# Four attention loops written out over the query blocks, and the output products spread over four rounds

## The chip, the cores and the metric

The kernel runs on one core of a Trainium2 chip. The metric is the device time of one execution in microseconds (us); less is better. A core has five engines with an instruction stream each: PE (matrix products), ACT (activations), DVE (vector), POOL (GpSimd) and SP, which here issues all transfers. They run on their own and wait for each other at semaphores.

## The reference, cut to what matters

Two graph layers on 4096 nodes of 512 features. The first (softmax over a sum of two logits under an adjacency matrix) isn't touched by the change. The second is multi-head attention with 8 heads of 64 under the same adjacency matrix:

```python
keys = jnp.einsum('nj,hjk->hnk', node_matrix, Wks)
queries = jnp.einsum('nj,hjk->hnk', node_matrix, Wqs)
values = jnp.einsum('nj,hjk->hnk', node_matrix, Wvs)
atts = jnp.einsum('hqk,hmk->hqm', queries, keys) / key_dim ** 0.5
atts = atts - 1e+16 * (1.0 - adj)[None, :, :]
atts = jax.nn.softmax(atts, axis=-1)
return jnp.einsum('hqm,hmk,hko->qo', atts, values, Wo)
```

Its result is added to the input of the layer.

## The kernel before

The kernel runs its stages one after the other; the last one, the attention of the second layer, takes the stretch from about 1005 us to the end. Only this stage is changed.

**Blocks, pairs, steps.** The 4096 queries are cut into 8 blocks of 512 (`NB`, index `qb`). In a block come 4 pairs of heads (`PAIRS`, index `r`), and in a pair 32 tiles of 128 keys (`NT`, index `kt`): 128 steps a block (`STEPS`), k = 32 r + kt. A step passes through the engines like this:

1. PE, `scores` (L1255): keys times queries, 6 matmuls, into one of three score buffers in PSUM (`SB = 3`).
2. ACT, `exps` (L692): the exponential, in place.
3. DVE, `masks` (L1055): times the 0/1 mask, into one of four `prob` buffers (`PB = 4`) in SBUF.
4. PE, `values` (L1291): values times prob, 4 matmuls, accumulated over the pair. POOL (L509 for the first two tiles of a pair, L513 for the rest) adds the same prob into `pool_sum`, for the denominators.

**Own steps.** For the nine tiles of `OWN` the way is another, so that POOL has fewer tiles to add. PE adds a large negative number where there is no edge (`block_out`, L1269, 4 matmuls), ACT takes the exponential twice (L691 into `own_prob`, which `values` reads, and L692 in place), and DVE adds the second into `own_sum` (L1005, or L1002 for the first of a pair). The other 23 tiles are `SHARED`: POOL makes 22 additions a pair. In the first pair of a block ACT also turns the mask of each own tile over, four steps ahead (`flip`, L676).

**End of a pair.** At the second step of the next pair (`JOIN` = 1) DVE waits for POOL's last addition and adds `pool_sum` to `own_sum` (L1012). PE makes the denominators from it (L1300), DVE inverts and divides (L1019, L1025), ACT and DVE split the result into high and low parts (L671 at kt 16, L1029 at kt 17). POOL may begin the next pair's sum only after the join.

**Output products.** The four output products of a block (`output`, L1275, 12 matmuls each, one for each 128 queries) are made during the first pair of the next block; DVE adds the layer's input (`add_x1`, L1034) and SP stores.

**What sets the order.** A list `ring` says which step or output takes which place; place number modulo 3 is the score buffer. All engines walk the same list. PE takes it in rounds of two places (`TOGETHER = 2`): both places' scores (or output), then `block_out` if the second place holds an own step, then the values of the steps of the round before. Hence an own step must stand second in its round. Before a place PE waits until the buffer of three places earlier has been read (`slot_free`): for a score by its DVE operation, for an output by `add_x1`. In block 0 the outputs' places stay empty, since there is no block before.

**Loops.** Block 0 is written out, and blocks 1 to 7 are a hardware loop on PE, ACT and DVE; on POOL all eight are a loop. SP has its own loop over blocks.

Of the kernel before, what the change touches and what calls it, by code (L numbers as in the profile page):

```python
# [40 lines left out]
NT = N // P  # L41
# [3 lines left out]
NB = N // BLK  # L45
# [17 lines left out]
PB = 4  # L63
OB = 2

OWN = (5, 9, 11, 15, 19, 21, 25, 29, 31)
SHARED = [k for k in range(N // P) if k not in OWN]
BLOCKED = -2.0 ** 120
KB = 1024
# [2 lines left out]
def graph_layers(nc, x, adj, w0, a_dst, wk, wq, wv, wo, out):  # L72
    ctx = ExitStack()
    with ctx:
# [145 lines left out]

        CONSTS = 8 + len(OWN)

# [5 lines left out]
        def shared_place(k):  # L228

            return k // NT * len(SHARED) + SHARED.index(k % NT)  # L230

        def own_place(k):
            return k // NT * len(OWN) + OWN.index(k % NT)

# [4 lines left out]
        def own_tile(place):  # L239
            return place // len(OWN) * NT + OWN[place % len(OWN)]  # L240

        assert len(SHARED) * PAIRS % PB == 0 and len(OWN) * PAIRS % OB == 0 and all(k % 2 for k in OWN)

# [1 line left out]

        LEAD = 4
        JOIN, SUM_UP, INVERT, DIVIDE, HIGH, LOW = 1, 3, (6, 8, 10, 13), 14, 16, 17
        after = {20: (0, 1), 27: (2, 3)}
        ring = []
        for k in range(STEPS):  # L250
            ring.append(("scores", k))
            for r in after.get(k, ()):
                ring.append(("output", r))
        TOGETHER = 2
        assert len(ring) % SB == 0 and len(ring) % TOGETHER == 0

        def projected(g, idx, s):

            if idx < PAIRS:
                return keys[:, s, idx, bass.ds(g * BLK, BLK)]  # L260
            return qst[:, idx - PAIRS, s, :]
# [199 lines left out]
        @block.gpsimd  # L461
        def _(pool):
            nc.gpsimd.memset(identf[:, :], 0.0).then_inc(zeroed, 1)
            nc.gpsimd.memset(identb[:, :], 0.0).then_inc(zeroed, 1)
            nc.gpsimd.memset(onesf[:, :], 1.0).then_inc(consts_ready, 1)
            nc.gpsimd.memset(eps_c, EPS).then_inc(consts_ready, 1)
            nc.gpsimd.memset(esplit[:, :, 2, :], 0.0).then_inc(e_zero, 1)
            nc.gpsimd.memset(vscale[:, :], 1.0).then_inc(zeroed, 1)
            pool.wait_ge(zeroed, 3)
            for kt in OWN:  # L470
                nc.gpsimd.memset(vscale[:, kt:kt + 1], float(EDGE_BYTE)).then_inc(consts_ready, 1)
            for m in (identf, identb):
                nc.gpsimd.affine_select(out=m[:, :], in_=m[:, :], compare_op=ALU.not_equal, fill=1.0, base=0,
                                        pattern=[[-1, P]], channel_multiplier=1).then_inc(consts_ready, 1)

            pool.wait_ge(w_abs, 4)
            nc.gpsimd.partition_all_reduce(wmax_all, wmax, P, RMAX).then_inc(w_max, 1)
            for m in range(4):  # L480
                pool.wait_ge(w_hi, m + 1)
                nc.gpsimd.tensor_tensor(wsplit[:, m, 1, :], wf[:, m, :], wsplit[:, m, 0, :], ALU.subtract).then_inc(w_lo, 1)


            pool.wait_ge(ext_done, 3)
            nc.gpsimd.partition_all_reduce(ext_all[:, :], ext[:, :], P, RMAX).then_inc(ext_all_done, 1)


            pool.sem_inc(d_sq, 4)
            with pool.Fori(0, NB) as g:  # L490
                for idx in range(8):
                    pool.wait_ge(d_hi, g * 8 + idx + 1)
                    pool.wait_ge(d_nrm, g * 8 + idx + 1)
                    high = projected(g, idx, 0)
                    nc.gpsimd.tensor_tensor(sq[:, idx % 2, :], high, high, ALU.mult).then_inc(d_sq, 1)  # L495
            pool.wait_ge(d_nm2, 2)
            nc.gpsimd.partition_all_reduce(nm2_all, nm2, P, RMAX).then_inc(d_nm2_all, 1)


            pool.sem_inc(pool_added, POOL_ADDS)  # L500
            with pool.Fori(0, NB) as qb:
                for r in range(PAIRS):
                    pair = PAIRS * qb + r
                    for n in range(1, len(SHARED)):
                        k = r * NT + SHARED[n]
                        pool.wait_ge(p_masked, STEPS * (qb + 1) + k + 1)
                        if n == 1:
                            pool.wait_ge(sums_joined, pair + 1)
                            nc.gpsimd.tensor_tensor(pool_sum, prob[:, (shared_place(k) - 1) % PB, :, :],  # L509
                                                    prob[:, shared_place(k) % PB, :, :], ALU.add).then_inc(pool_added, 1)  # L510
                        else:
                            pool.wait_ge(pool_added, POOL_ADDS * (pair + 1) + n - 1)
                            nc.gpsimd.tensor_tensor(pool_sum, pool_sum, prob[:, shared_place(k) % PB, :, :], ALU.add).then_inc(pool_added, 1)  # L513
# [3 lines left out]
        def _(act):  # L517
# [160 lines left out]
            def exps(qb, first):  # L678
                for at, (kind, k) in enumerate(ring):
                    if kind == "output":  # L680
                        continue
                    if k + LEAD in OWN:
                        flip(qb, k + LEAD)
                    act.wait_ge(s_ready, STEPS * (qb + 1) + k + 1)
                    sc = score[at % SB][:, :, :]
                    if k % NT in OWN:
                        place = own_place(k)
                        used = own_tile(place - OB)
                        if place >= OB or not first:
                            act.wait_ge(pv_done, PB + STEPS * qb + used + 1)  # L690
                        nc.scalar.activation(own_prob[place % OB], sc, ACT.Exp, bias=neg_shift, scale=alpha).then_inc(own_exp, 1)  # L691
                    nc.scalar.activation(sc, sc, ACT.Exp, bias=neg_shift, scale=alpha).then_inc(s_exp, 1)  # L692
                    if k % NT == 1 and k > NT:
                        copy_attention(qb, k // NT - 1, first)
                    elif k == 1 and not first:
                        copy_attention(qb - 1, PAIRS - 1)
                    if k % NT == HIGH and k > NT:
                        attention_high(qb, k // NT - 1)
                    elif k == HIGH and not first:
                        attention_high(qb - 1, PAIRS - 1)  # L700

            exps(0, True)
            with act.Fori(1, NB) as qb:
                exps(qb, False)
            copy_attention(NB - 1, PAIRS - 1)
            attention_high(NB - 1, PAIRS - 1)
# [3 lines left out]
        def _(dve):  # L710
# [356 lines left out]
                            attention_low(*done)  # L1067

            masks(0, True)
            with dve.Fori(1, NB) as qb:  # L1070
                masks(qb, False)
            join(NB - 1, PAIRS - 1)
            for j in range(TB):
# [8 lines left out]
        def _(pe):  # L1082
# [248 lines left out]
            def attention(qb, first):  # L1331

                for at in range(0, len(ring), TOGETHER):
                    for a in range(at, at + TOGETHER):
                        slot_free(qb, first, a)
                        place(qb, first, a)
                    if ring[at + 1][0] == "scores" and ring[at + 1][1] % NT in OWN:
                        block_out(qb, ring[at + 1][1], (at + 1) % SB)
                    for a in range(at - TOGETHER, at):
                        gather(qb, first, a)  # L1340

            attention(0, True)
            with pe.Fori(1, NB) as qb:
                attention(qb, False)
            for at in range(-TOGETHER, 0):
                values(NB - 1, ring[at][1])
# [28 lines left out]
```

## Time and profile before

| | |
|---|---|
| median of 3 runs | 2972.14 us (2971.12 to 2974.49) |
| profiled execution, own time | 2975.23 us |
| its span | 2973.4 us |
| PE busy | 2864.4 us (96%) |
| DVE / ACT / POOL busy | 65% / 63% / 59% |
| a block of the loop, start to start | 242.1 us |
| transfers in the last stage | 0.07 of the engines' time |

The span is the profiled execution from its first to its last instruction. In rows of the timeline, a line gives start, duration, engine, line, operation, output and input, how many instructions are merged, and in brackets how long the engine had been idle before and what released it. The chain is the path followed back from the last instruction; "issue" in it is time in which an engine waited for nothing that the profile shows, and a q behind the engine's name is its instruction sequencer.

### The profile page before, as it was taken

What the parts mean: (1) busy time and instruction counts of PE and PEld (TensorE: products, weight loads), DVE (VectorE), ACT (ScalarE), POOL (GpSimd) and SP (SyncE); (2) the same over time, 40 slices, a digit from 0 to 9 for tenths busy, and PEclk for the clock granted to TensorE, in tenths of its full rate; (3) what the DMA queues carried; (4) which work ended last, traced back from release to release, by engine and by line L of the source; (5) the groups of instructions that cost most, each with busy time, mean ns of one, the idle gap of its engine ahead of it and who ended that gap; (6) DMA issues with size and microseconds to landing.
All of it is one profiled execution on the core that took longest, in us unless ns stands there. A gap on an engine that the chain in (4) does not pass through costs nothing.

```text
span 2973.4 us, 51819 instructions
## 1 busy us (share of the span) xinstructions
PE 2864.4 (96%) x17712; PEld 1090.9 (37%) x17728; DVE 1918.5 (65%) x2154; ACT 1860.6 (63%) x1800; POOL 1746.2 (59%) x796
## 2 busy tenths in 40 slices
PE   7879999998999799999999999999999999999998
PEld 3435555554444323333333333333333333333332
DVE  7883333333444377768767867776776876786776
ACT  2442222222222388878878877887887887887785
POOL 0200000000222389879978988897987997898886
PEclk9989999999999999999999999999999999999999
DMA  7236656552000100100010010010010001001000
GB/s 215 78 108 220 198 185 199 185 191 86 29 29 32 68 4 5 43 26 5 26 41 8 17 42 13 8 41 26 5 44 26 5 26 41 8 12 44 19 1 22
DMA packets 95145, 176.64 MB, mean 59 GB/s; under 512 B 27728, under 2 KB 44112, under 8 KB 93904
## 3 DMA queue, kind: packets, MB, share of 16 engines
q1 hardware_dynamic: 94928, 173.83, 18.0%
q8 instruction: 126, 2.06, 0.3%
q14 instruction: 91, 0.75, 0.1%
HBM read 127.14 MB, written 46.66 MB: 58 GB/s over the span
## 4 chain that ended last, share of the span: by engine, by line
PE 88%; DVE 4%; issue 3%; ACT 2%; DMA 1%; POOL 0%; SPq 0%; DVEq 0%; ACTq 0%; POOLq 0%
PE bank L1291 29%; PE score L1255 23%; PE score L1140 15%; PE score L1219 6%; PE score L1269 5%; PE score L1207 3%; PE score L1275 3%; PE score L1111 2%; ACT score L692 1%; DVE work L1055 1%; PE score L1125 1%; PE bank L1125 1%; PE bank L1300 1%; DVE nodes L852 1%; DVE wide L856 1%
## 5 line engine op out<-in xcount | busy, mean ns | idle before, releaser
L513 POOL TENSOR_TENSOR work<-work 128x1024 f32<-128x1024 f32 x672 | 1584.6, 2358 | 157.6 <-DVE work L1055 108.6
L692 ACT ACTIVATE score<-score,small 128x1024 f32<-128x1024 f32 x1024 | 1186.6, 1175 | 287.4 <-PE score L1255 267.9
L1055 DVE TENSOR_TENSOR work<-score,wide 128x1024 f32<-128x1024 f32 x736 | 884.8, 1220 | 181.9 <-ACT score L692 153.8
L1255 PE MATMUL score<-wide 64*128 64x512 f16 x6144 | 759.6, 378 | 35.9 <-DVE work L1055 29.5
L1291 PE MATMUL bank<-work,nodes 128*64 128x512 f32 x2944 | 731.0, 601 | 0.6 <-DVE work L1055 0.4
L495 POOL TENSOR_TENSOR wide<-wide 128x512 bf16 (+1 forms) x64 | 66.5, 1040 | 769.5 <-issue 575.8
L1255 PEld LDWEIGHTS score<-wide 64*128 64x128 f16 x6144 | 254.6, 94 | 701.8 <-DVE work L1055 222.9
L1140 PE MATMUL score<-wide,work 128*128 128x512 f16 x2048 | 487.1, 378 | 13.3 <-DVE wide L856 13.3
L1005 DVE SCALAR_TENSOR_TENSOR work<-score,work 128x1024 f32<-128x1024 f32 x256 | 313.4, 1224 | 232.9 <-ACT score L692 232.9
L691 ACT ACTIVATE wide<-score,small 128x1024 f32<-128x1024 f32 x288 | 346.8, 1204 | 70.8 <-PE score L1269 50.7
L1291 PE MATMUL bank<-wide,nodes 128*64 128x512 f32 x1152 | 297.0, 594 | 0.0
L1291 PEld LDWEIGHTS bank<-work,nodes 128*64 128x64 f32 x2944 | 187.9, 136 | 280.0 <-issue 208.4
L780 DVE TENSOR_SCALAR work<-work 128x1024 bf16<-128x1024 f32 x128 | 88.0, 693 | 270.6 <-PE bank L1125 188.9
L1219 PE MATMUL score<-wide,work 128*128 128x512 f16 x768 | 176.2, 383 | 5.0 <-POOL wide L495 4.2
L565 ACT ACTIVATE work<-score 128x1024 fp8e4<-128x1024 bf16 x64 | 65.4, 1025 | 183.9 <-PE score L1125 179.1
L1269 PE MATMUL score<-wide,work 128*64 128x512 fp8e4 x1152 | 179.2, 391 | 0.0
L1141 PE MATMUL score<-work 128*128 128x24 f16 x1024 | 178.7, 175 | 0.0
L565 ACT ACTIVATE work<-bank 128x1024 fp8e4<-128x1024 bf16 x64 | 65.4, 1026 | 179.9 <-PE bank L1125 179.9
L1140 PEld LDWEIGHTS score<-wide,work 128*128 128x128 fp8e4 x2048 | 128.9, 96 | 123.4 <-issue 13.5
L509 POOL TENSOR_TENSOR work<-work 128x1024 f32<-128x1024 f32 x32 | 75.3, 2355 | 116.4 <-DVE work L1012 102.8
L1141 PEld LDWEIGHTS score<-work 128*128 128x128 fp8e4 x1024 | 98.0, 96 | 123.6 <-issue 1.9
L1291 PEld LDWEIGHTS bank<-wide,nodes 128*64 128x64 f32 x1152 | 81.5, 137 | 164.2 <-issue 164.2
(114 smaller groups left out, 1775.7 us busy)
## 6 DMA issues: line engine op xcount, KB each, us to landing
work<-in_adj_dram SPq DMA_DIRECT2D x128, 512.0 KB, 4.4
adjt_dram<-work SPq DMA_DIRECT2D x32, 512.0 KB, 5.2
wide<-adjt_dram SPq DMA_DIRECT2D x32, 512.0 KB, 3.5
nodes<-in_x_dram SPq DMA_DIRECT2D x8, 1024.0 KB, 12.7
work<-in_x_dram SPq DMA_DIRECT2D x32, 256.0 KB, 3.8
x_dram<-nodes SPq DMA_DIRECT2D x32, 256.0 KB, 4.1
q_dram<-wide SPq DMA_DIRECT2D x32, 256.0 KB, 2.0
wide<-q_dram SPq DMA_DIRECT2D x32, 256.0 KB, 2.6
```

What stands on the lines that cost most here:

```text
L513: nc.gpsimd.tensor_tensor(pool_sum, pool_sum, prob[:, shared_place(k) % PB, :, :], ALU.add).then_inc(pool_added, 1)
L565: nc.scalar.activation(adjt[:, u, c * CW:(c + 1) * CW], bank[4 + c].bitcast(BF16), ACT.Copy, saturate=False).then_inc(c_adjt, 1)
L691: nc.scalar.activation(own_prob[place % OB], sc, ACT.Exp, bias=neg_shift, scale=alpha).then_inc(own_exp, 1)
L692: nc.scalar.activation(sc, sc, ACT.Exp, bias=neg_shift, scale=alpha).then_inc(s_exp, 1)
L1005: nc.vector.scalar_tensor_tensor(out=own_sum, in0=sc, scalar=float(EDGE_BYTE), in1=own_sum, op0=ALU.mult, op1=ALU.add).then_inc(p_masked, 1)
L1055: nc.vector.tensor_tensor(prob[:, place % PB, :, :].rearrange("p h (t n) -> p h t n", t=TB), score[at % SB][:, :, :].rearrange("p h (t n) ...
L1140: nc.tensor.matmul(bank[u], w, emx_parts[:, k, s, :], start=first and s == 0, stop=last_k and s == parts - 1)
L1141: return nc.tensor.matmul(bank[2 + u][:, 0:3 * H], w, e_parts[:, k, :, :].rearrange("p s h -> p (s h)"), start=first, stop=last_k)
L1219: last = nc.tensor.matmul(bank[4 + idx % 2], w[:, ws, c, pair * P:(pair + 1) * P], htd[:, u, hs, c, :], start=n == 0, stop=n == len(PRODUC ...
L1255: last = nc.tensor.matmul(score[buf][:, e, :], keys[rows, ks, r, kt * P:(kt + 1) * P], qs[r][rows, s, :], start=n == 0, stop=n == 2 and kt ...
L1269: last = nc.tensor.matmul(score[buf][cols, e, :], blocker[:, cols], mask_float[:, :, kt, :], start=False, stop=True)
L1291: last = nc.tensor.matmul(bank[6][e * HD:(e + 1) * HD, :], nodes[:, kt, (2 * r + e) * HD:(2 * r + e + 1) * HD], p[:, e, :], start=kt == 0, ...
```

## The change

It has three parts. The loops over `qb` of PE, ACT, DVE and POOL become Python loops, so that each block's instructions are written out one behind another, with constants where registers stood; SP keeps its loop. The outputs move from two places of two (behind steps 20 and 27) to four places of one (behind steps 20, 22, 26 and 28). With them the parity of the places changes, and so the own tile 21 becomes 17: an own step must still stand second in its round, which a new assertion checks.

```diff
-OWN = (5, 9, 11, 15, 19, 21, 25, 29, 31)
+OWN = (5, 9, 11, 15, 17, 19, 25, 29, 31)
...
-        after = {20: (0, 1), 27: (2, 3)}
+        after = {20: 0, 22: 1, 26: 2, 28: 3}
         ring = []
         for k in range(STEPS):
             ring.append(("scores", k))
-            for r in after.get(k, ()):
-                ring.append(("output", r))
+            if k in after:
+                ring.append(("output", after[k]))
         TOGETHER = 2
         assert len(ring) % SB == 0 and len(ring) % TOGETHER == 0
+        assert all(at % TOGETHER == 1 for at, (kind, k) in enumerate(ring) if kind == "scores" and k % NT in OWN)
...
-            with pool.Fori(0, NB) as qb:
+            for qb in range(NB):
...
-            with act.Fori(1, NB) as qb:
+            for qb in range(1, NB):
...
-            with dve.Fori(1, NB) as qb:
+            for qb in range(1, NB):
...
-            with pe.Fori(1, NB) as qb:
+            for qb in range(1, NB):
```

On PE, in the first pair of a block of the loop, from step 20 to step 30, this stands before (L1255 scores, L1275 an output, L1269 the blocking of an own step, L1291 values, two matmuls a row; the REGISTER_ALU rows compute what to wait for):

```order
L1255 MATMUL score<-wide 128x512 x6
L1308 REGISTER_ALU
L1275 MATMUL score<-work 128x512 x12
L1291 MATMUL bank<-work,nodes 64x512 x2
L1285 REGISTER_ALU
L1291 MATMUL bank<-wide,nodes 64x512 x2
L1308 REGISTER_ALU
L1275 MATMUL score<-work 128x512 x12
L1308 REGISTER_ALU
L1255 MATMUL score<-wide 128x512 x6
L1264 REGISTER_ALU
L1269 MATMUL score<-wide,work 64x512 x4
```

The second pair of products stands together further on, with the values of steps 26 and 27 behind it. Now the same place reads, with every line number one higher:

```order
L1256 MATMUL score<-wide 128x512 x6
L1276 MATMUL score<-work 128x512 x12
L1292 MATMUL bank<-work,nodes 64x512 x2
L1292 MATMUL bank<-wide,nodes 64x512 x2
L1256 MATMUL score<-wide 128x512 x12
L1292 MATMUL bank<-work,nodes 64x512 x2
L1276 MATMUL score<-work 128x512 x12
L1256 MATMUL score<-wide 128x512 x6
L1292 MATMUL bank<-work,nodes 64x512 x4
L1256 MATMUL score<-wide 128x512 x12
```

Two whole score steps (21 and 22) have moved in between the first product and the second, and the register instructions are gone.

On DVE, from step 15 of a pair to the join in the next (L1055 the mask of a shared step, L1005 an own step, L1029 the low part, L1012 the join), the order before was this:

```order
L1005 SCALAR_TENSOR_TENSOR work<-score,work 128x1024 [waits p_masked,s_exp]
L1055 TENSOR_TENSOR work<-score,wide 128x1024 [waits pool_added,pv_done,s_exp] x2
L1029 TENSOR_TENSOR work<-bank,work 128x512 [waits ot_high]
L1055 TENSOR_TENSOR work<-score,wide 128x1024 [waits pool_added,pv_done,s_exp]
L1005 SCALAR_TENSOR_TENSOR work<-score,work 128x1024 [waits p_masked,s_exp]
L1055 TENSOR_TENSOR work<-score,wide 128x1024 [waits pool_added,pv_done,s_exp]
L1005 SCALAR_TENSOR_TENSOR work<-score,work 128x1024 [waits p_masked,s_exp]
L1055 TENSOR_TENSOR work<-score,wide 128x1024 [waits pool_added,pv_done,s_exp] x3
L1005 SCALAR_TENSOR_TENSOR work<-score,work 128x1024 [waits p_masked,s_exp]
```

Now it is this, again with line numbers one higher:

```order
L1006 SCALAR_TENSOR_TENSOR work<-score,work 128x1024 [waits p_masked,s_exp]
L1056 TENSOR_TENSOR work<-score,wide 128x1024 [waits pool_added,pv_done,s_exp]
L1006 SCALAR_TENSOR_TENSOR work<-score,work 128x1024 [waits p_masked,s_exp]
L1030 TENSOR_TENSOR work<-bank,work 128x512 [waits ot_high]
L1056 TENSOR_TENSOR work<-score,wide 128x1024 [waits pool_added,pv_done,s_exp]
L1006 SCALAR_TENSOR_TENSOR work<-score,work 128x1024 [waits p_masked,s_exp]
L1056 TENSOR_TENSOR work<-score,wide 128x1024 [waits pool_added,pv_done,s_exp] x5
L1006 SCALAR_TENSOR_TENSOR work<-score,work 128x1024 [waits p_masked,s_exp]
```

Three own steps (15, 17, 19) now alternate with single shared ones, and five shared steps (20 to 24) follow in a row; POOL has one addition to make for each shared step.

## Rows read from the trace of the kernel before

**Rows 1.** The page's busy times, shares of the span and instruction counts.

```profile
PE 2864.4 (96%) x17712; PEld 1090.9 (37%) x17728; DVE 1918.5 (65%) x2154; ACT 1860.6 (63%) x1800; POOL 1746.2 (59%) x796
```

**Rows 2.** The chain: start, us, what; four of the 32 denominator products.

```profile
1204.29 0.86 PE bank L1300 x4
1261.20 0.86 PE bank L1300 x4
...
1444.55 0.86 PE bank L1300 x4
...
2713.85 0.86 PE bank L1300 x4
```

**Rows 3.** The chain at the end of block 1, where DVE's loop jumps back.

```profile
1492.01 0.06 DVEq L1070
1492.08 3.08 issue
```

**Rows 4.** PE's timeline, first pair of block 4, steps 12 to 31.

```profile
1757.12 1.47 PE L1255 MATMUL score<-wide 64*128 64x512 f16 x12
...
1760.39 1.47 PE L1255 MATMUL score<-wide 64*128 64x512 f16 x12
...
1764.06 1.47 PE L1255 MATMUL score<-wide 64*128 64x512 f16 x12
...
1771.00 0.82 PE L1255 MATMUL score<-wide 64*128 64x512 f16 x6
...
1776.32 2.76 PE L1275 MATMUL score<-work 128*128 128x512 f16 x12
...
1784.19 0.82 PE L1255 MATMUL score<-wide 64*128 64x512 f16 x6 [0.54 <-DVE work L1005]
1785.32 0.82 PE L1255 MATMUL score<-wide 64*128 64x512 f16 x6 [0.31 <-DVE work L1055]
...
1802.21 0.82 PE L1255 MATMUL score<-wide 64*128 64x512 f16 x6 [0.67 <-DVE work L1055]
...
1805.24 1.47 PE L1255 MATMUL score<-wide 64*128 64x512 f16 x12
```

**Rows 5.** POOL's timeline, around the ends of two pairs and through a third.

```profile
1199.65 2.35 POOL L509 TENSOR_TENSOR work<-work 128x1024 f32<-128x1024 f32 x1 [2.73 <-DVE work L1012]
...
1257.00 2.35 POOL L509 TENSOR_TENSOR work<-work 128x1024 f32<-128x1024 f32 x1 [3.32 <-DVE work L1012]
...
1870.17 34.08 POOL L513 TENSOR_TENSOR work<-work 128x1024 f32<-128x1024 f32 x14
1904.79 16.97 POOL L513 TENSOR_TENSOR work<-work 128x1024 f32<-128x1024 f32 x7 [0.53 <-DVE work L1055]
1924.52 2.36 POOL L509 TENSOR_TENSOR work<-work 128x1024 f32<-128x1024 f32 x1 [2.76 <-DVE work L1012]
```

**Rows 6.** DVE's timeline, the same pair: masks of steps 18 and 20, the join.

```profile
1896.12 1.21 DVE L1055 TENSOR_TENSOR work<-score,wide 128x1024 f32<-128x1024 f32 x1
...
1899.73 1.22 DVE L1055 TENSOR_TENSOR work<-score,wide 128x1024 f32<-128x1024 f32 x1
...
1923.23 1.21 DVE L1012 TENSOR_TENSOR work<-work 128x1024 f32<-128x1024 f32 x1
```

**Rows 7.** ACT's timeline, the same pair: an own step's two exponentials (step 19).

```profile
1896.04 1.21 ACT L691 ACTIVATE wide<-score,small 128x1024 f32<-128x1024 f32 x1
1897.15 2.46 ACT L692 ACTIVATE score<-score,small 128x1024 f32<-128x1024 f32 x2
```

**Rows 8.** PE's timeline, first pair of block 0: step 20, and the next pair's start.

```profile
1055.49 0.82 PE L1255 MATMUL score<-wide 64*128 64x512 f16 x6
...
1080.46 1.47 PE L1255 MATMUL score<-wide 64*128 64x512 f16 x12
```

**Rows 9.** The timeline behind the last block, POOL's last additions and the join.

```profile
2929.68 16.96 POOL L513 TENSOR_TENSOR work<-work 128x1024 f32<-128x1024 f32 x7 [0.54 <-DVE work L1055]
...
2946.74 1.23 DVE L1012 TENSOR_TENSOR work<-work 128x1024 f32<-128x1024 f32 x1 [0.97 <-POOL work L513]
```

## The prediction

> **What bounds the kernel now.** I read the busy line of the page first: PE is busy 96% of the span, every other engine 65% or less [rows 1]. So only time in which PE stands still in the last stage can be won, and anything that the change does to DVE, ACT or POOL counts only where PE comes to wait for it. Then PE's timeline through a block, to get the price of a round [rows 4]. A round of two shared steps takes 1760.39 - 1757.12 = 3.27 us, a round whose second step is an own one 1764.06 - 1760.39 = 3.67 us. The denominators' four matmuls take 0.86 us in the chain [rows 2]; the values of one step are four matmuls of the same shape, so I take 0.86 for them too. A pair of 7 shared rounds, 9 own rounds and the denominators is then 22.89 + 33.03 + 0.86 = 56.78 us, with no gap. That sets a scale for the two places where time is lost: the end of a block, and the outputs.
>
> **Part 1: the loops written out.** From one block's first denominators to the next block's are (2713.85 - 1261.20) / 6 = 242.11 us; of this 1444.55 - 1261.20 = 183.35 lie in the same block [rows 2]. The last pair of a block up to the next block's first therefore takes 58.76 us. Where block 0, which is written out, runs into the loop, the same stretch is 1261.20 - 1204.29 = 56.91 us [rows 2], only 0.13 over the 56.78. The difference, 1.85 us, happens at the 6 jumps back: 11.1 us. The chain shows what it is: DVE executes the loop's branch, and then 3.08 us pass in which it waits for nothing the profile shows [rows 3]; the mask of the new block's first step comes late, and PE's fourth step waits for that buffer. Written out, there is no branch, so I book -11.1 us. It could be down to -12 if the 0.13 at each block's start also shrinks with the register instructions gone, and I see no way to less than -10 except the rivals below.
>
> The Trainium skill (Advanced Engine Details and Errata, Control Flow Timing) gives a compare-and-branch as about 108 ns. By that figure six jumps would cost 0.65 us and this part would be worth almost nothing. The row above shows 3.08 us behind the branch instruction, so the measurement decides; what the page times can at most be the instruction itself (0.06 us here) and not what follows it.
>
> **Part 2: the outputs in four rounds.** Before, steps 16 to 31 of the first pair with all four outputs last 1805.24 - 1764.06 = 41.18 us [rows 4]. PE waits in it three times for a buffer: 0.54 and 0.31 us at steps 24 and 25, 0.67 us at step 31. The cause is the same each time: two outputs side by side leave the rounds around them with one score or none, and the chain score, exponential, mask (about 2.6 us) isn't covered any more.
>
> The new rounds, priced from the same rows: a round of one score, one output and two steps' values is 1776.32 - 1771.00 = 5.32. Leaving out one step's values takes 0.86 off a round. So: steps (16, 17) and (18, 19), both own rounds now, 7.34; (20, output 0) 5.32; (21, 22) with one step's values 2.41; (output 1, 23) 5.32; (24, 25) own, one step's values 2.81; (26, output 2) 5.32; (27, 28) 2.41; (output 3, 29), own, 5.32 + 0.40 = 5.72; (30, 31) own, 2.81. Sum 39.46, which is 1.72 less than before. Following the chain through these rounds, every buffer is asked for 0.2 us or more after its mask can be ready, with two exceptions that are just even: output 0's place, which is three behind step 18, and the fourth step of the next pair, which needs the second next pair's first mask. I allow 0.1 for them: 1.6 per block, 7 blocks have outputs, -11.3 us. Bounds: the three waits alone are 1.52, and if the moved own step gave a wait of 0.6 somewhere here it would be 1.1, so -8 to -12.
>
> Block 0 has the empty places. From its step 20 to the next pair PE takes 1080.46 - 1055.49 = 24.97 us [rows 8]. There the chain of 2.6 us is what counts, since two of three buffers turn over. Following it with the same rounds I find waits of about 0.1, 0.85, 0.4, 0.5 and 0.5 us, some 2.3 in place of about 3. I book -0.8 us, between +1 and -2.
>
> **Part 3: own tile 17 in place of 21.** PE's work is the same (nine own rounds a pair). What changes is who is late. ACT has one exponential more ahead of step 18: from the first of an own step to the second are 1897.15 - 1896.04 = 1.11 us [rows 7]. The mask of step 18 began at 1896.12 [rows 6]; it now begins 1.1 later and is done at 1898.45. PE asks for that buffer at step 21, which has become 0.40 later: by the rounds at 1898.74. So it holds, by 0.3 us, and ACT recovers in its next gap.
>
> POOL is the closer call. It makes 14 additions in 34.08 us, one each (34.08 - 2.35) / 13 = 2.44 [rows 5]. A shared round brings two additions, 4.88 against PE's 3.27, so it falls behind by 1.6; an own round brings one, and it catches up by 1.2. The triple 15, 17, 19 lets POOL run dry: it starts the addition of step 20 only when its mask is there, 1899.73 + 1.22 + 0.40 = 1901.35 [rows 6]. From about 1901.45 nine additions are left (20 to 24, 26, 27, 28, 30): the last ends at 1901.45 + 8 x 2.44 + 2.35 = 1923.3. Before it ended at 1904.79 + 16.97 = 1921.76 [rows 5]. DVE reaches the join at 1923.23 [rows 6]: 1.5 us of spare time have become about -0.1 to -0.2. Queued behind the join on DVE are the masks of the next pair's steps 2 and 3, and PE waits for the first of them at its step 5. How much it can bear is seen at block 0's end: there the join came 57.35 - 56.78 = 0.57 us late (1199.65 to 1257.00 [rows 5]), and PE lost 0.13. So 0.44 us are free, and this part costs nothing at the 23 joins that follow a pair without outputs, as POOL runs dry again in each pair and the lag isn't handed on.
>
> At the very end nothing hides it. The last join waits for POOL, 0.97 us, and all that follows waits for the join [rows 9]. POOL's last addition comes 1.5 us later: +1.5 us.
>
> **Sum.** -11.1 - 11.3 - 0.8 + 1.5 = -21.7 us. The profiled execution took 2975.2 by its own time (span 2973.4), 3 above the median of the runs, 2972.1. So 2953.5 for a profiled execution and 2950 for the median; I expect no other effect of the profile on the difference.
>
> **The rivals.**
>
> *The join stalls PE (ends on the other side).* Place: the second step of each pair that follows one without outputs, 23 times. If POOL is later than I find, PE loses what is over 0.44 us: 23 us for each full microsecond. My lateness is 0.1 to 0.2, so there are 0.25 to 0.35 in hand, from sums of a dozen roundings. With 0.7 in its place the loss is 6 us and the time 2956; from 1.38 on (21.7 / 23 = 0.94 over) the kernel is slower, 2972 and more. For it: POOL is occupied 22 x 2.44 = 53.7 of 56.8 us of a pair. Against it: it never carries a lag over a pair's end, and the additions are alike to 0.01 us. Chance 0.12, a sixth of it beyond the point.
>
> *The stall isn't the jump's but the stream's.* Straight code seven times as long could have to be waited for too. If each block still lost its 1.85, part 1 falls away: 2961. If every pair of blocks 1 to 7 lost it, 27 x 1.85 = 50 us come on top of a gain of 10.6: about 3011; it decides from 0.4 us a pair. Against it: block 0 is straight code on PE, ACT and DVE, and its pairs take 56.78 as well; within the loop the 183 us between jumps hold only the outputs' waits. Chance 0.08, of which 0.02 for slower.
>
> The Trainium skill (Runtime: NRT & Kernel Launch, Instruction fetch mechanics) has it that a taken branch out of the fetched window must wait for its target, while straight code is fetched ahead, mostly hidden. The chain's 3.08 us behind the branch agree; for a stream of this length no run here shows it yet.
>
> *The outputs' gain doesn't come.* The waits only move, to the two even places or into ACT's flips, which now stand at steps 11, 13 and 15 together. ACT's own round with a flip is about 3.8 against 3.67, so a small lag is possible. Then -11.1 + 1.5 and half of part 2: 2956; with none of it 2962. Chance 0.06.
>
> *My forecast*, all three parts as above, 2945 to 2956: 0.74.
>
> **How the numbers follow.** Likeliest 2950. Range 2945 to 2959: the lower end takes -12 twice, -2 for block 0 and +0.5 at the tail, the upper end the weaker halves of the join and output rivals; beyond lie about 0.12 above and 0.05 below. A measurement of this kernel tells about 0.2% (6 us) from no change. Faster by more than that: 0.93. Within it 0.03 (a join lateness near 1.3, or part 1 and half of part 2 missing). Slower 0.04 (the two cases above).
>
> **What would show it.** Part 1: denominators of a block's last pair to the next block's first 56.9 us at all seven block ends, no 3 us of "issue" in DVE's chain. Part 2: 39.5 us from step 16 to the next pair, no wait of PE above 0.2 there. Part 3: POOL idle about 1.5 us less before its first addition of a pair and idle before the additions of steps 18 and 20 instead; DVE waits for POOL at the join 0.1 to 0.2 us; pairs still 56.78. Tail: the last join waits 2.5 us. I would be wrong if pairs are longer than 56.8 (join or stream), or if outputs show new waits.

## The result, and the profile after

The changed kernel takes 2955.6 us (median of 4 runs, 2953.1 to 2956.5), the kernel before 2972.1 on the same chip: ratio 0.9939 [0.9923, 0.9955], so 0.6% faster. The profiled execution took 2956.13 us (span 2954.3), before 2975.23 (span 2973.4): 19.1 less, where the medians say 16.5.

The busy line, as in [rows 1], is hardly different, PE has 19 us less to stand still in:

```profile
PE 2864.6 (97%) x17712; PEld 1090.0 (37%) x17728; DVE 1920.5 (65%) x2154; ACT 1852.1 (63%) x1800; POOL 1745.5 (59%) x796
```

PE's timeline at the denominators of the changed kernel. Between the first two rows lies a pair without outputs, between the second and the third the end of block 0, and between the last two the end of block 1:

```profile
1142.41 1.03 PE L1301 MATMUL bank<-work,onesf 128*64 128x512 f32 x4
1199.43 1.02 PE L1301 MATMUL bank<-work,onesf 128*64 128x512 f32 x4
1256.47 1.02 PE L1301 MATMUL bank<-work,onesf 128*64 128x512 f32 x4
...
1438.80 1.02 PE L1301 MATMUL bank<-work,onesf 128*64 128x512 f32 x4
1495.84 1.02 PE L1301 MATMUL bank<-work,onesf 128*64 128x512 f32 x4
```

The end of block 1 takes 1495.84 - 1438.80 = 57.04 us, where the ends with a jump took 58.49 to 59.03 before: the stall of [rows 3] is gone. But a pair without outputs takes 1199.43 - 1142.41 = 57.02 too, and that was 56.78 before. PE's timeline of the first pair of block 4, from step 16 to the next pair's start, answers to [rows 4]:

```profile
1753.71 1.47 PE L1256 MATMUL score<-wide 64*128 64x512 f16 x12
...
1761.05 0.82 PE L1256 MATMUL score<-wide 64*128 64x512 f16 x6
1761.81 2.76 PE L1276 MATMUL score<-work 128*128 128x512 f16 x12
...
1768.78 2.76 PE L1276 MATMUL score<-work 128*128 128x512 f16 x12
...
1793.17 1.47 PE L1256 MATMUL score<-wide 64*128 64x512 f16 x12
```

1793.17 - 1753.71 = 39.46 us, to the hundredth what the rounds add up to in the prediction, and no row there has a bracket, so PE waits for nothing. From denominators to denominators such a pair takes 68.26 instead of 69.79.

POOL's timeline and DVE's join behind a pair without outputs, which answer to [rows 5] and [rows 6], show who is late:

```profile
1138.44 2.35 POOL L510 TENSOR_TENSOR work<-work 128x1024 f32<-128x1024 f32 x1 [1.47 <-DVE work L1013]
1140.94 27.36 POOL L514 TENSOR_TENSOR work<-work 128x1024 f32<-128x1024 f32 x11
1168.71 2.36 POOL L514 TENSOR_TENSOR work<-work 128x1024 f32<-128x1024 f32 x1 [0.41 <-DVE work L1056]
1171.64 22.35 POOL L514 TENSOR_TENSOR work<-work 128x1024 f32<-128x1024 f32 x9 [0.57 <-DVE work L1056]
...
1194.09 1.23 DVE L1013 TENSOR_TENSOR work<-work 128x1024 f32<-128x1024 f32 x1 [0.58 <-POOL work L514]
```

Eleven additions in 27.36 us are (27.36 - 2.36) / 10 = 2.50 us apart, not 2.44 as in [rows 5]. POOL runs dry at steps 18 and 20 (0.41 and 0.57), as predicted, but then nine additions take 22.35, and DVE, which waited at no join but the last one before ([rows 6], [rows 9]), waits 0.58 us. The join starts 1.74 us behind the start of PE's round of steps 2 and 3 (1192.35 us). Before, this was 1.08, so the join is 0.66 us late. The chain of the whole execution now runs through this place; a piece of it (start, us, what):

```profile
1176.54 0.02 POOLq L513
1176.56 0.09 issue
1176.65 2.36 POOL work L514
...
1191.63 2.37 POOL work L514
...
1194.09 0.09 DVE work L1013
...
1195.24 1.23 DVE work L1056
1196.47 0.05 issue
1196.51 0.82 PE score L1256 x6
```

Nine additions, the join, the next mask, then PE's scores. Between two additions stands an instruction of POOL's sequencer of its own, L513, the wait for POOL's own previous addition. Before, in the loop, there was no such instruction: the lines of the additions' waits (L506, L512) held register instructions only.

The stage's start, where POOL's loop was entered, was not in the prediction. First the chain before, then POOL's timeline after:

```profile
1021.47 4.79 issue
1026.27 2.34 POOL work L509
...
1028.73 1.24 DVE work L1055
1029.96 0.05 issue
1030.01 0.82 PE score L1255 x6
```

```profile
1020.13 2.35 POOL L510 TENSOR_TENSOR work<-work 128x1024 f32<-128x1024 f32 x1 [6.93 <-DVE work L1056]
```

Before, POOL began its first addition 4.8 us after everything it needed was there. PE stood still for 3.64 us, and then worked at a granted clock of 0.72 from 1030 to 1036 us: eight value matmuls took 3.03 us in the chain, against 1.87 later. After, the first addition follows its mask without such a pause, and PE has no such wait. From the first score to the first denominators it was 84.95 us and is 78.53.

The end answers to [rows 9]. First PE before, then DVE and PE after, behind the last block:

```profile
2948.12 1.08 PE L1300 MATMUL bank<-work,onesf 128*64 128x512 f32 x4 [2.65 <-DVE work L1012]
```

```profile
2927.54 1.22 DVE L1013 TENSOR_TENSOR work<-work 128x1024 f32<-128x1024 f32 x1 [3.37 <-POOL work L514]
...
2928.91 1.98 PE L1301 MATMUL bank<-work,onesf 128*64 128x512 f32 x4 [4.88 <-DVE work L1013]
```

Added up in the profiles, from the stage's first score on:

| part | before | after | difference | predicted |
|---|---|---|---|---|
| start to first denominators | 84.95 | 78.53 | -6.4 | -0.8 |
| 6 block ends with a jump (mean) | 58.76 | 57.04 | -10.3 | -11.1 |
| block 0's end | 56.91 | 57.04 | +0.1 | 0 |
| 7 pairs with outputs | 69.79 | 68.26 | -10.8 | -11.3 |
| 16 other pairs (14 at 57.04, 2 at 57.3) | 56.78 | 57.04 | +4.7 | 0 |
| last steady denominators to the end | 76.21 | 78.56 | +2.35 | +1.5 |
| sum | | | -20.3 | -21.7 |

The stages ahead, which the change doesn't touch, were 1.2 us longer in this execution; in all the traces of this study the stage's first score lies between 1001.5 and 1008.5 us.

### The profile page after: what moved, and what is told of

Read it like the earlier page. It is cut to its first block, busy times and chain, and to the rows that moved or that the text cites. A ratio compares the mean times of both kernels' runs of the same rounds, so it can differ in the third digit from the quotient of the medians.

```text
span 2954.3 us, 47251 instructions
## 1 busy us (share of the span) xinstructions
PE 2864.6 (97%) x17712; PEld 1090.0 (37%) x17728; DVE 1920.5 (65%) x2154; ACT 1852.1 (63%) x1800; POOL 1745.5 (59%) x796
## 4 chain that ended last, share of the span: by engine, by line
PE 72%; POOL 16%; DVE 5%; issue 3%; ACT 2%; DMA 1%; SPq 0%; POOLq 0%; DVEq 0%; ACTq 0%
PE bank L1292 20%; PE score L1256 16%; POOL work L514 16%; PE score L1141 15%; PE score L1220 6%; PE score L1270 4%; PE score L1208 3%; PE score L1276 3%; DVE work L1056 2%; PE score L1112 2%; ACT score L693 1%; PE score L1126 1%; PE bank L1126 1%; PE bank L1301 1%; DVE nodes L853 1%
## 5 line engine op out<-in xcount | busy, mean ns | idle before, releaser
L514 POOL TENSOR_TENSOR work<-work 128x1024 f32<-128x1024 f32 x672 | 1584.0, 2357 | 186.9 <-DVE work L1056 103.4
L1256 PE MATMUL score<-wide 64*128 64x512 f16 x6144 | 761.2, 378 | 14.0 <-DVE work L1056 11.3
L651 ACT CAST wide<-score 128x512 f16<-128x512 f32 (+1 forms) x64 | 37.4, 585 | 145.6 <-PE score L1220 145.6
```

The costliest lines, as they stand in the source:

```text
L1256: last = nc.tensor.matmul(score[buf][:, e, :], keys[rows, ks, r, kt * P:(kt + 1) * P], qs[r][rows, s, :], start=n == 0, stop=n == 2 and kt ...
```

## The experiments

Times are medians of the runs. Ratios are against the kernel before on the same chip at the same time, which took 2974.6 us beside the first four variants and 2973.4 beside the next four; the last four are single runs, beside 2972.2 and 2972.8. "Pairs" are pairs without outputs, "ends" block ends between blocks of the loop, "first" pairs with outputs, all from denominators to denominators in the trace.

| kernel | us | ratio | pairs | ends | first |
|---|---|---|---|---|---|
| before | 2972.1 | | 56.78 | 58.5-59.0 | 69.79 |
| changed | 2955.6 | 0.9939 [0.9923, 0.9955] | 57.04 | 57.04 | 68.26 |
| loops_only | 2957.2 | 0.9942 [0.9925, 0.9959] | 56.78 | 56.82 | 69.53 |
| ring_only | 2967.9 | 0.9975 [0.9965, 0.9984] | 56.77 | 58.5-59.0 | 68.42 |
| own17_only | 2972.0 | 0.9990 [0.9980, 0.9999] | 56.77 | 58.5-58.9 | 69.09 |
| pool_only | 2970.6 | 0.9988 [0.9978, 0.9997] | 56.78 | 58.6-59.3 | 69.79 |
| pool_loop | 2954.3 | 0.9933 [0.9919, 0.9946] | 56.77 | 56.82 | 68.25 |
| waits_swapped | 2947.9 | 0.9913 [0.9899, 0.9926] | 56.77 | 56.82 | 68.25 |
| own23 | 2947.9 | 0.9911 [0.9896, 0.9926] | 56.77 | 56.83 | 68.25 |
| own23_swapped | 2945.3 | 0.9904 [0.9888, 0.9919] | 56.78 | 56.83 | 68.25 |
| dose | 2955.5 | one run | 57.04 | 57.04 | 68.25 |
| own23_dose | 2946.1 | one run | 56.77 | 56.83 | 68.26 |
| dose3 | 2967.8 | one run | 57.55 | 57.55 | 68.25 |
| dose6 | 2985.0 | one run | 58.30 | 58.30 | 68.26 |

### The parts alone

**loops_only** is the kernel before with the four loops written out:

```diff
-            with pool.Fori(0, NB) as qb:
+            for qb in range(NB):
-            with act.Fori(1, NB) as qb:
+            for qb in range(1, NB):
```

(and the same for DVE and PE).

> The kernel before with only the four loops written out; outputs at 20 and 27 and own tile 21 as before. Theory A (lateness of POOL at the join, made of the moved own tile and of POOL's additions being 2.50 us apart when written out against 2.44 in the loop): the block ends lose 1.85 us less at 6 places (-11.1), the stage's start 4 to 5 us less (POOL's loop entry), pairs without outputs stay at 56.78 us, since 22 x 0.06 = 1.3 us of lateness still fit into the 1.5 of spare time plus what PE can bear; the tail is up to 0.9 longer. About 2957. Rival B (any written-out code costs PE 0.26 us a pair, by its own fetching): pairs of 57.04 here too, about 2963.

**ring_only** is the kernel before with the new places of the outputs and own tile 17, loops kept.

> The kernel before with only the new places of the outputs and own tile 17 for 21; all loops kept. Theory A: the first pairs of blocks 1 to 7 are 1.5 us shorter each (-10.8), pairs without outputs 56.78 (POOL's additions 2.44 apart, join 0.1 to 0.2 late, which PE bears), tail +1.5, block ends still lose 1.85 at the jumps: about 2962. Rival C (the triple of own steps costs the 0.26 us through ACT and DVE, whatever POOL does): pairs of 57.04, about 2967.

**own17_only** is the kernel before with one line changed:

```diff
-OWN = (5, 9, 11, 15, 19, 21, 25, 29, 31)
+OWN = (5, 9, 11, 15, 17, 19, 25, 29, 31)
```

> The kernel before with only own tile 17 in place of 21 (loops kept, outputs at 20 and 27). Theory A: pairs without outputs 56.78, POOL's spare time at the join down from 1.5 to about -0.1, tail +1.5; about 2973.5, no difference that can be measured. Rival C: pairs 57.04, about 2979.

**pool_only** writes out POOL's loop alone.

> The kernel before with only POOL's loop written out. Theory A: the wait of 3.64 us at the stage's start goes (-4), block ends still lose 1.8 (DVE's jump), additions 2.50 apart but the join still in time, pairs 56.78, tail up to +0.9: about 2969. If the start's wait isn't POOL's loop entry, no change: 2972.

What was measured: with loops_only the stage is 17.5 us shorter: the six ends fall to 56.82, and the start loses its wait. pool_only separates these two: with POOL alone written out the start is already 6.1 us shorter (78.87 for 84.95), while the ends stay at 58.6 us and more, so the ends' stall is the jump of DVE, ACT or PE and the start's is POOL's loop. No run separates the three jumps; the chain names DVE's. In pool_only's chain the end of block 1 still shows the pause behind DVE's branch:

```profile
1484.69 0.06 DVEq L1070
1484.75 2.88 issue
1487.63 0.07 DVEq L1070
```

The new places and the own tile together shorten first pairs by 1.37 us, the own tile alone by 0.70. That half is no effect of the outputs' places: the 0.54 us of [rows 4] were a wait for the DVE operation of own step 21 (L1005), and step 21 is a shared step now. In own17_only PE's timeline through the first pair of block 4 has these two waits left, where [rows 4] have three larger ones:

```profile
1777.38 1.08 PE L1291 MATMUL bank<-work,nodes 128*64 128x512 f32 x4 [0.21 <-DVE work L1055]
1796.03 0.82 PE L1255 MATMUL score<-wide 64*128 64x512 f16 x6 [0.67 <-DVE work L1055]
```

And with loops kept, tile 17 costs no pair anything: 56.77 us in both. So neither part by itself lengthens the pairs. Only the two together do. Alone the loops win 17.5 us of the stage, and the new places with the own tile 10.4 (ring_only); together they win only 20.3.

The whole time of ring_only missed the 2962: it came 6.7 us under the 2974.6 beside it, and not 10. Its stage is 10.4 shorter, but begins at 1008.5 us where it began at 1005.6 before, which the edit doesn't touch. Differences of 2 or 3 us between whole times are therefore read from the stage. For own17_only the 0.70 us a first pair hadn't been expected.

### Who makes the pairs longer

Three theories stood. One: POOL's additions, 0.06 us further apart in written-out form, make the join late beyond what PE can bear. Two: PE's or DVE's longer stream. Three: the own tile's lateness alone. **pool_loop** is the changed kernel with POOL's loop back:

```diff
-            for qb in range(NB):
+            with pool.Fori(0, NB) as qb:
```

> The changed kernel with POOL's loop over blocks put back as a hardware loop (the other three stay written out). Theory A: additions 2.44 us apart again, join in time for PE, pairs without outputs 56.78 in place of 57.04 (-0.26 at 22 places) and no pair of 57.3; the stage's start loses its 4 us again; tail 1 us shorter. About 2952 to 2953. Rival B or C (the 0.26 are not POOL's): pairs stay 57.04 and the start's 4 us come on top: about 2960.

**waits_swapped** is the changed kernel with the two waits ahead of an addition in the other order:

```diff
+                        if n > 1:
+                            pool.wait_ge(pool_added, POOL_ADDS * (pair + 1) + n - 1)
                         pool.wait_ge(p_masked, STEPS * (qb + 1) + k + 1)
...
                         else:
-                            pool.wait_ge(pool_added, POOL_ADDS * (pair + 1) + n - 1)
```

> The changed kernel with the two waits ahead of each POOL addition (L514) in the other order: its own previous addition first, the masked tile second. The wait that is written second becomes an instruction of its own, the first rides on the addition. Theory A: additions 2.43 us apart, pairs 56.78, tail 0.5 us shorter, so 2949 to 2950. Rival B or C: additions 2.43 apart and pairs still 57.04, 2955.

**own23** is the changed kernel with tile 23 as own in place of 17:

```diff
-OWN = (5, 9, 11, 15, 17, 19, 25, 29, 31)
+OWN = (5, 9, 11, 15, 19, 23, 25, 29, 31)
```

> The changed kernel with own tile 23 in place of 17 (own 5, 9, 11, 15, 19, 23, 25, 29, 31), waits and all else as in the change. No five shared steps in a row any more. Theory A: POOL's last addition of a pair ends about 22 x 0.06 - 0.5 = 0.8 us later than in the kernel before, in time for the join; pairs 56.78, tail 1.5 us shorter: 2948. Rival B (written-out code itself): pairs 57.04, 2954. Rival C (the triple) gives 56.78 as well.

All three bring the pairs back to 56.77, each by another way, and their whole times lie within 1.4 us of the ones expected. POOL's timeline in the second pair of block 0, first of pool_loop, then of waits_swapped, then of own23:

```profile
1145.57 26.72 POOL L514 TENSOR_TENSOR work<-work 128x1024 f32<-128x1024 f32 x11
```

```profile
1136.30 26.73 POOL L515 TENSOR_TENSOR work<-work 128x1024 f32<-128x1024 f32 x11
```

```profile
1138.94 29.86 POOL L514 TENSOR_TENSOR work<-work 128x1024 f32<-128x1024 f32 x12
1169.24 12.35 POOL L514 TENSOR_TENSOR work<-work 128x1024 f32<-128x1024 f32 x5 [0.44 <-POOL work L514]
```

Eleven in 26.72 and 26.73 us are 2.44 apart, with the loop and with the waits swapped. own23 leaves them 2.50 apart, (29.86 - 2.36) / 11, and has short pairs all the same, since POOL never runs dry in such a pair: it works from the join on and is done in time. (The view of own23 ends at 1180 us and so shows five additions in its second row.) So it takes both: the slower additions and the place of the own tile. Theory two falls, since PE's and DVE's streams are those of the changed kernel in pool_loop and waits_swapped; theory three falls, since the place alone costs nothing in own17_only, pool_loop and waits_swapped.

Two more readings bear the theory out. In own17_only and pool_loop, tile 17 with POOL in its loop, DVE waits 0.16 to 0.20 us at the joins where the trace shows a wait: the 0.1 to 0.2 of the prediction. And what PE can bear can be read from join to denominators. In the changed kernel the next denominators start 5.34 us behind the start of the join (1199.43 - 1194.09), and so they do in dose3 and dose6 below, however late the join is. In own23, where DVE doesn't wait, it is 5.76 us. So PE bears 0.42 us, where the prediction had 0.44, and the join of the changed kernel is 0.42 + 0.26 = 0.68 us late. Three joins of own23 come 0.23 to 0.26 us late by the same measure (5.50 to 5.53), and the pairs still take 56.77 or 56.78.

What the order of the waits does is seen in what stands on each line. First the changed kernel, then waits_swapped, all instructions of the line:

```profile
L513 POOLq EVENT_SEMAPHORE  x672: 17/17/17, 1022.5 to 2925.0; - x168
```

```profile
L509 POOLq EVENT_SEMAPHORE  x672: 17/17/17, 1015.9 to 2911.5; - x168
```

The wait that is written last becomes an instruction of its own. On L513 that is the wait for the previous addition, which comes true only when that addition ends, so the instruction and the issue behind it follow each addition. On L509 of waits_swapped it is the wait for the mask, which is mostly true already. That it passes while the previous addition runs is inferred from the 2.44; no view shows it.

### The dose

If the join is at the limit in the changed kernel, any further lateness must come out one to one. So POOL gets small fills of a tile that this stage doesn't read, ahead of a pair's last addition: one in **dose** and, with tile 23, in **own23_dose**.

```diff
                             nc.gpsimd.tensor_tensor(pool_sum, pool_sum, prob[:, shared_place(k) % PB, :, :], ALU.add).then_inc(pool_added, 1)
+                        if n == len(SHARED) - 2:
+                            nc.gpsimd.memset(identf[:, :], 0.0).then_inc(zeroed, 1)
```

> The changed kernel with one small extra operation on POOL in each pair (a memset of 128 columns, ahead of the pair's last addition), an operation that nobody reads. Theory A: in the change PE already pays for each ns of POOL's lateness at the join, so every pair without outputs grows by just what the operation takes of POOL's time (0.1 to 0.3 us each, read from its row), 23 joins: pairs of 57.15 to 57.35, the whole 3 to 7 us longer. If the join isn't what PE waits for, pairs stay at 57.04.

> The same extra operation in the kernel with own tile 23 in place of 17. Theory A: here POOL has spare time at the join, and the operation costs the pairs nothing: 56.78 still; only the tail grows by it.

dose took 2955.5 us with pairs of 57.04, which its expectation names for the case that the join isn't what PE waits for, and own23_dose 2946.1 with 56.77 and no longer end. POOL's timeline in dose shows why neither says anything:

```profile
1649.96 19.86 POOL L514 TENSOR_TENSOR work<-work 128x1024 f32<-128x1024 f32 x8 [0.56 <-DVE work L1058]
1669.76 0.21 POOL L516 MEMSET identf<- 128x128 f32 x1
1669.97 2.35 POOL L514 TENSOR_TENSOR work<-work 128x1024 f32<-128x1024 f32 x1
```

The fill waits for nothing and lies in the 0.14 us that stand between two additions anyway. The last addition began 1669.97 - (1649.96 + 7 x 2.50) = 2.51 us after the one before it, as always: no dose was given. So three and six fills, each waiting for the one before:

```diff
+                        if n == len(SHARED) - 2:
+                            for again in range(3):
+                                pool.wait_ge(zeroed, 3 + 3 * pair + again)
+                                nc.gpsimd.memset(identf[:, :], 0.0).then_inc(zeroed, 1)
```

> The changed kernel, with three small fills of an unused tile on POOL before the last addition of each pair, each waiting for the one before, so that they can't all lie in the gap between two additions. Together they should push the last addition out by 0.7 to 1.0 us. If the pairs' 0.26 us too much is what the join's lateness leaves above a bearable 0.44, every further bit must come out one to one: pairs without outputs 57.7 to 58.1 us in place of 57.03, and the last join waits 0.7 to 1.0 longer. If the 0.26 comes from something else, such as PE's longer stream, the pairs stay at 57.03.

> As before with six fills in place of three: 1.6 to 2.1 us in all by the join's theory, and so pairs of 58.6 to 59.2 us, twice the step of the run with three. Pairs with outputs in them, behind whose join PE stands no closer, should grow as well, since their join comes late by the same. By the other theory, 57.03.

dose3 took 2967.8 us (one run; before 2972.8), dose6 2985.0. POOL's timeline, first of dose3, then of dose6:

```profile
1655.76 17.39 POOL L514 TENSOR_TENSOR work<-work 128x1024 f32<-128x1024 f32 x7 [0.43 <-POOL work L514]
1673.09 0.72 POOL L518 MEMSET identf<- 128x128 f32 x3
1673.78 2.36 POOL L514 TENSOR_TENSOR work<-work 128x1024 f32<-128x1024 f32 x1
```

```profile
1657.12 19.85 POOL L514 TENSOR_TENSOR work<-work 128x1024 f32<-128x1024 f32 x8 [0.56 <-DVE work L1060]
1676.91 1.51 POOL L518 MEMSET identf<- 128x128 f32 x6
1678.39 2.35 POOL L514 TENSOR_TENSOR work<-work 128x1024 f32<-128x1024 f32 x1
```

The last addition begins 1673.78 - (1655.76 + 6 x 2.50) = 3.02 us after the one before it, 0.52 later than the usual 2.50, and in dose6 1678.39 - (1657.12 + 7 x 2.50) = 3.77, 1.27 later. The pairs take 57.55 and 58.30 us: 0.51 and 1.26 more, and DVE's wait at the join grows from 0.6 to 1.1 and 1.9 us. The fills were smaller than I had expected, and so both pairs lie below the ranges named, but one to one holds to 0.02 us. One part of the expectation of dose6 missed: pairs with outputs stay at 68.25 and 68.26. Behind their outputs the join has time to spare.

### The best combination

**own23_swapped** is the changed kernel with tile 23 and the waits in the other order.

> Both: own tile 23 in place of 17 and POOL's two waits in the other order. Theory A: as own23, with the join earlier still and the tail 0.8 us shorter: 2947. It is what the theory points to as the best version.

It has the lowest median, 0.9904 of before [0.9888, 0.9919]; the intervals of own23 and waits_swapped overlap with it. Since the pairs are at 56.78 with either edit alone, what it wins over them lies at the very end. From the last denominators but one to the end it takes 76.7 us, own23 78.1 and waits_swapped 78.6. The last join waits little:

```profile
2916.09 1.23 DVE L1014 TENSOR_TENSOR work<-work 128x1024 f32<-128x1024 f32 x1 [0.67 <-POOL work L515]
2917.47 1.98 PE L1302 MATMUL bank<-work,onesf 128*64 128x512 f32 x4 [2.18 <-DVE work L1014]
```

## Why the prediction was right or wrong

The time came to 2955.6, within 2945 to 2959 and 5.6 above the likeliest value. Two terms held, one fell, one was missing. That the last two nearly cancel is luck: without the missing term's 5.7 us it would have been 2961, outside the range.

**Part 1, the jumps (-11.1): right.** With loops_only the ends are 56.82, so the jumps were worth 6 x (58.76 - 56.82) = 11.6 us, within the bounds given. In the changed kernel 1.3 of it is given back by the late join. Straight code showed no stall of its own on PE, ACT or DVE: in own23, all written out, every pair takes 56.77 or 56.78, so the rival of the stream fell. The pause of some 3 us is still there with POOL alone written out (pool_only) and gone with all four.

The Trainium skill (Advanced Engine Details and Errata, Control Flow Timing) with its 108 ns a branch gives an estimate of 0.65 us for the six jumps, where 11.6 were measured, so its figure can't be used for a jump back over a body this long. The Trainium skill's rule that a taken branch out of the fetched window must wait for its target (Runtime: NRT & Kernel Launch, Instruction fetch mechanics) fits the 3.08 and 2.88 us behind DVE's branch, and its straight code that is mostly hidden fits the pairs of 56.78 us; no trace shows the fetching itself.

**Part 2, the outputs (-11.3 and -0.8): right in size, the cause half right.** The first pairs gave 7 x 1.53 = 10.8. In block 0, from step 16 to the next pair's start, 31.91 us became 31.20, so -0.7. The prediction gave one cause for all the waits, two outputs side by side; but the own tile makes 0.70 of the 1.53 without any output moved.

**Part 3, the own tile (0 in the pairs, +1.5 at the end): wrong.** The step that failed is "the last ends at 1901.45 + 8 x 2.44 + 2.35 = 1923.3". The 2.44 was read in the loop and carried over to code that is written out, where it is 2.50. Eight times 0.06 is 0.5; with the 0.1 to 0.2 that I had, the join is some 0.7 late, and over the bearable 0.44 that is 0.26 a pair. The measured pairs are 57.04 - 56.78 = 0.26 longer, and the join is 0.66 to 0.68 late by the traces. What happened is the first rival, to which the prediction gave 0.12, in its line "with 0.7 in its place the loss is 6 us". Its mechanism, its bearable lateness and its price were right. The measured loss is 6.2 us: 4.7 in the 16 pairs, of which two are longer by 0.53, and 7 times 0.22 at the ends. The doses show the slope of one, pool_loop and waits_swapped that the 0.06 us is the cause.

At the end 1.5 became 2.35. The join waits 2.4 us longer, not 1.5: again the slower additions (0.5), and with them one pause (0.3, below). With POOL's loop kept, in ring_only, the join waits 2.58 - 0.97 = 1.6 longer, so the 1.5 was right for the loop. PE's four denominator matmuls then took 1.98 us after 4.88 idle, where they took 1.08 after 2.65. The clock granted from 2928 to 2936 us was 0.50, the lower of PE's two levels:

```profile
2928.00:2936.00 8.00, 1.98 (x4) 0.32 (x4) 5.16 (x7) 0.58 (x1) 0.00 (x0) 0.50 0.00 0
```

The columns are the stretch, its length, the busy time of PE, PEld, DVE, ACT and POOL, the granted clock and the transfers. The length of the idle time alone doesn't decide it: in own23_swapped the same matmuls took 1.98 us after only 2.18 idle.

**Missing: POOL's loop entry, -5.7 us.** I looked for jumps back and not for the entry. The chain of before had it plainly, 4.79 us of issue ahead of POOL's first addition, and an idle PE of 3.64 us behind it with a lower clock after. It is about the size of the failed term and of the other sign, so the sum of the stage, -20.3 against -21.7, is closer than its parts. The 5.7 are of one pair of executions: up to the first denominators it took 82.1 to 85.0 us in the four kernels that keep POOL's loop, and 78.4 to 79.8 in the ten without.

The 5.6 above the likeliest value are these: the medians differ by 2.6 less than the two profiled executions, which I had assumed to stand alike over their medians; the untouched stages were 1.2 longer; 1.4 is the stage; the sum was rounded down by 0.4.

## What to carry to other kernels

A duration read in a loop holds for the loop's form of the code: where the form changes, the gap between instructions is a term of its own, and on an engine with 22 operations of 2.44 us in a pair of 56.8, 0.06 us an operation decides. Of several waits ahead of an instruction, write first the one that comes true last; this is shown here for POOL's additions, where it is the wait for the engine's own previous result. And where loops are written out, price their entry as well as their jumps.

## What the runs showed that was not expected

- Of two waits on constants ahead of a POOL addition, the one written second is an instruction of its own and costs 0.06 us an addition on POOL when it waits for POOL's previous addition (2.50 us against 2.44 apart), and nothing measurable when it waits for the mask.
- The entry into POOL's loop cost 4.79 us of issue in before and 5.46 in pool_loop, more than DVE's jump back (3.08 and 2.88).
- Written out, POOL's stream shows pauses of 0.43 to 0.45 us between additions that usually stand 0.14 apart, seven in the changed kernel. From one to the next it is 64 additions four times, 128 once and 192 once. Two of the seven fell among the additions of a pair behind the place where POOL runs dry, and these are the two pairs of 57.30 and 57.31 us: 0.27 longer than the rest, where the pause makes the additions 0.29 later, again about one to one. A third fell in the last pair. Here is the first:

```profile
2373.48 14.85 POOL L514 TENSOR_TENSOR work<-work 128x1024 f32<-128x1024 f32 x6
2388.75 2.36 POOL L514 TENSOR_TENSOR work<-work 128x1024 f32<-128x1024 f32 x1 [0.43 <-POOL work L514]
```

  The cause stays open. No kernel with POOL's loop kept shows such a pause. waits_swapped shows none under that name either, but one of its pairs took 56.90 us, and in it POOL waited 0.86 us at step 20 in place of 0.56. The regular number of additions would suit the fetching of code, but no run here tells.
- Written out, what waits for DVE in a pair is a little earlier, perhaps for want of the register instructions, which no run tests by themselves: loops_only has first pairs of 69.53 in place of 69.79 and ends of 56.82 in place of the 56.91 of block 0.
